# One block for experts, combine and attention with feed-forward, and the last values behind the last queries and keys

### Which function is being tuned?

```python
x = _layernorm(x + linear_attention(x))   # 8 heads, decayed state
x = _layernorm(x + experts(x))            # 8 experts, the best 2 of each token, weighted by the gate
x = _layernorm(x + topk_attention(x))     # q, k, v; the best 32 scores of each row
x = _layernorm(x + fp4_ffn(x))            # activations and weights rounded to FP4 in blocks of 16

def topk_attention(x):
    q, k, v = x @ Wq.T + bq, x @ Wk.T + bk, x @ Wv.T + bv
    scores = einsum('bqe,bke->bqk', q, k)
    vals, idx = top_k(scores, 32)
    sparse = zeros_like(scores).at[..., idx].set(vals)
    return einsum('bqk,bke->bqe', sparse / (sparse.sum(-1, keepdims=True) + 1e-10), v)
```

### What does the change do?

The expert stage, the combine and the last stage become one Block. What the ends of the two Blocks stood for is put into waits: SyncE waits for all expert stores (and for the rounding of the feed-forward's weights) ahead of its first load of answers; in the last stage TensorE waits for all q and k ahead of the first scores and for all v behind them, and GpSimd waits for q, k and v ahead of the two memsets that ScalarE's first copy of scores waits for. In the combine, the last chunk's q and k are made ahead of its v. The two PSUM banks of the scores become the last two, which the combine doesn't use. The rest of the diff is indentation, left out here.

```diff
-def stage_experts(nc, g):
+def stage_experts(nc, g, block):
...
+        g.answered = [(stored, STORED + (NS + 1) // 2 * 16), (stored1[1], NS // 2 * 16), (g.early_stored, 16 * EARLY)]
+        g.rounded = (round_step, 3 * PARTS * ROUND)
...
-        with nc.Block() as block:
...
-                pool.wait_ge(stored, STORED + (NS + 1) // 2 * 16)
-                pool.wait_ge(stored1[1], NS // 2 * 16)
-                pool.wait_ge(g.early_stored, 16 * EARLY)

-def stage_combine(nc, g):
+def stage_combine(nc, g, block):
...
-        with nc.Block() as block:
+        g.scorable, g.weighable, g.combined = (qk_free, NC * 2 * KD), (v_free, NC * 2), (x2_done, NC)
...
+            for answer in g.answered:
+                sp.wait_ge(*answer)
+            sp.wait_ge(*g.rounded)
             load_answers(0)
...
-                for c in range(NC):
-                    values(c)
-                    if c + 1 < NC:
-                        turn(c + 1)
-                    queries_and_keys(c)
+            for c in range(NC - 1):
+                values(c)
+                turn(c + 1)
+                queries_and_keys(c)
+            pe.wait_ge(x_lo_done, NC * KD)
+            queries_and_keys(NC - 1)
+            values(NC - 1)

-def stage_attention_and_ffn(nc, g):
+def stage_attention_and_ffn(nc, g, block):
...
-        score_ps = bank("score_ps", SEQ)
...
         own_ps = bank("own4_ps")
+        score_ps = bank("score_ps", SEQ)
...
-        with nc.Block() as block:
...
+            pool.wait_ge(*g.scorable)
+            pool.wait_ge(*g.weighable)
             nc.gpsimd.memset(minus_one[:, :], -1.0).then_inc(bias_set, 1)
...
+            pe.wait_ge(*g.scorable)
             score(0, 0)
             score(0, 1)
+            pe.wait_ge(*g.weighable)
             slots(one)
...
-            stage_experts(nc, g)
+            block = ctx.enter_context(nc.Block())
+            stage_experts(nc, g, block)
...
-                stage_combine(nc, g)
-                stage_attention_and_ffn(nc, g)
+                stage_combine(nc, g, block)
+                stage_attention_and_ffn(nc, g, block)
```

More of the change, by code:

```diff
@@ new lines, in _, with cut_up, cut_x, cut_h @@
+        @block.scalar
+        def _(act):
+            def cut_up(i, n):
+                if n % (NG // 2) == 0:
+                    act.wait_ge(up_in[n // (NG // 2)], i * 16 + 16)
+                nc.scalar.copy(up_hi[:, n * G:(n + 1) * G, :],
+                               up_raw[:, n * G * PIECE:(n + 1) * G * PIECE].rearrange("p (m n) -> p m n", m=G)
+                               ).then_inc(up_hi_done, 1)
+            def cut_x(i):
+                for d in range(KD):
+                    act.wait_ge(turned, i * 2 + d + 1)
+                    nc.scalar.copy(x_hi[:, d, :], turn_ps[d][:, 0:BLK]).then_inc(x_hi_done, 1)
+            def cut_h(i, n):
+                act.wait_ge(h_made, i * NG + n + 1)
+                if n == 0:
+                    act.wait_ge(y_full, i * TB)
+                nc.scalar.copy(h_hi[:, n * G:(n + 1) * G, :],
+                               up_ps[n % 2][:, :].rearrange("p (m i) -> p m i", m=G)).then_inc(h_hi_done, 1)
+            def cut_down(i):
+                act.wait_ge(down_in, i * 16 + 16)
+                nc.scalar.copy(down_hi[:, :, :], down_raw[:, :].rearrange("p (m n) -> p m n", m=NMF)
+                               ).then_inc(down_hi_done, 1)
+            def keep_x(s):
+                act.wait_ge(up_full, GROUPS + max(s * 2 - 2, 0))
+                for d in range(KD):
+                    act.wait_ge(turned, TURNS + s * 2 + d + 1)
+                    nc.scalar.copy(xT1[s % 2][:, d, :], turn_ps[d][:, 0:P]).then_inc(x1_kept, 1)
+            def single(s):
+                for half in range(2):
+                    act.wait_ge(gate_full, GROUPS + s * 2 + half + 1)
+                    act.wait_ge(gate_free, GROUPS + 2 + (s * 2 - 2 + half + 1 if s else 0))
+                    nc.scalar.activation(tanh[:, half, :], gate_ps[half][:, :], ACT.Tanh,
+                                         scale=0.5).then_inc(tanh_done, 1)
+                if s + 1 < NS:
+                    keep_x(s + 1)
+                act.wait_ge(stored, STORED)
+                if s >= 2:
+                    act.wait_ge(stored1[s % 2], (0 if s % 2 else STORED) + s // 2 * 16)
+                act.wait_ge(y_full, OUTS + s + 1)
+                nc.scalar.copy(y_out[:, s % 2, :], y_ps[s % 2][:, 0:DM]).then_inc(y_free, 1)
+            def one(i, more, first=False):
+                for n in range(NG + 1):
+                    if n < NG:
+                        act.wait_ge(gate_full, i * NG + n + 1)
+                        act.wait_ge(gate_free, i * NG + n + 1)
+                        nc.scalar.activation(tanh[:, n % 2, :], gate_ps[n % 2][:, :], ACT.Tanh,
+                                             scale=0.5).then_inc(tanh_done, 1)
+                    if n:
+                        cut_h(i, n - 1)
+                        if more:
+                            act.wait_ge(up_full, i * NG + n)
+                            cut_up(i + 1, n - 1)
+                if more:
+                    cut_x(i + 1)
+                else:
+                    keep_x(0)
+                act.wait_ge(stored, i * TB * 16)
+                for t in range(TB):
+                    act.wait_ge(y_full, i * TB + t + 1)
+                    nc.scalar.copy(y_out[:, t, :], y_ps[t][:, 0:DM]).then_inc(y_free, 1)
+                if more:
+                    cut_down(i + 1)
+            cut_up(0, 0)
+            cut_x(0)
+            for n in range(1, NG):
+                cut_up(0, n)
+            cut_down(0)
+            blocks(act, one)
+            for s in range(NS):
+                single(s)
@@ L2057, in stage_attention_and_ffn, with _, load_answers @@
-def stage_attention_and_ffn(nc, g):
+        g.scorable, g.weighable, g.combined = (qk_free, NC * 2 * KD), (v_free, NC * 2), (x2_done, NC)
+        @block.sync
+        def _(sp):
+            loads = [(w[:, :, :], src) for w, src in zip(whole, (g.Wq1T, g.Wk1T, g.Wv1T))]
+            loads += [(bq[:, :], g.bq1), (bk[:, :], g.bk1), (bv[:, :], g.bv1.partition_broadcast(P))]
+            def load_answers(c):
+                if c >= 2:
+                    sp.wait_ge(x2_done, c - 1)
+                sp.dma_start(y[:, c % 2, :, :].rearrange("p (b k) d -> p b (k d)", k=2),
+                             g.answers[c]).then_inc(answers_in[c % 2], 16)
+            for answer in g.answered:
+                sp.wait_ge(*answer)
+            sp.wait_ge(*g.rounded)
+            load_answers(0)
+            for dst, src in loads:
+                sp.dma_start(dst, src).then_inc(weights_in, 16)
+            for c in range(1, NC):
+                load_answers(c)
@@ new lines, in _, with spread @@
+        @block.gpsimd
+        def _(pool):
+            def spread(c):
+                s = c % 2
+                pool.wait_ge(var_ready, c + 1)
+                if c >= 2:
+                    pool.wait_ge(x2_done, c - 1)
+                nc.gpsimd.tensor_tensor(away[:, :], mv[:, s, :, 0], minus_one[:, :], ALU.mult).then_inc(pool_step, 1)
+                nc.gpsimd.tensor_tensor(rstd[:, s, :], vare[:, :], g.neg_half[:, 0:B],
+                                        ALU.pow).then_inc(pool_step, 1)
+                pool.wait_ge(pool_step, c * 2 + 2)
+                nc.gpsimd.tensor_tensor(shift[:, s, :], away[:, :], rstd[:, s, :], ALU.mult).then_inc(shift_done, 1)
+            nc.gpsimd.memset(minus_one[:, :], -1.0).then_inc(minus_set, 1)
+            pool.wait_ge(minus_set, 1)
+            for c in range(NC):
+                if c:
+                    pool.wait_ge(shift_done, c)
+                spread(c)
@@ new lines, in _, with add_bias, combine, rest @@
+        @block.vector
+        def _(dve):
+            steps = Steps(dve_step)
+            def add_bias(c):
+                for k in range(2):
+                    dve.wait_ge(v_full, c * 2 + k + 1)
+                    nc.vector.tensor_tensor(g.v[:, c * B + 2 * k:c * B + 2 * k + 2, :],
+                                            v_ps[k][:, :].rearrange("p (b n) -> p b n", b=2),
+                                            bv[:, :].unsqueeze(1).to_broadcast([P, 2, DM]),
+                                            ALU.add).then_inc(v_free, 1)
+            def combine(c):
+                s = c % 2
+                dve.wait_ge(answers_in[s], c // 2 * 16 + 16)
+                pre = y[:, s, 0:2 * B:2, :]
+                for b in range(B):
+                    last = nc.vector.scalar_tensor_tensor(
+                        out=pre[:, b, :], in0=y[:, s, 2 * b, :], scalar=g.share[:, c * B + b, 0:1],
+                        in1=g.rows[:, c * B + b, :], op0=ALU.mult, op1=ALU.add)
+                last.then_inc(dve_step, steps.one())
+                dve.wait_ge(dve_step, steps.value())
+                for b in range(B):
+                    last = nc.vector.scalar_tensor_tensor(
```

(226 more changed lines are left out.)

1713 lines of the change are left out of this document (684 added, 1029 removed).

### What does the profiler show before the change?

One profiled execution on the slowest core, in us unless ns is written; L12 is line 12 of the kernel. 1 busy time (PEld: TensorE's weight loads), 2 busy tenths in 40 slices (PEclk: granted clock), 3 DMA queues, 4 the chain that ended last, 5 costly groups with the idle time before them and its releaser, 6 DMA issues. The chain is left out here.

```text
span 1864.8 us, 31717 instructions
## 1 busy us (share of the span) xinstructions
PE 1740.7 (93%) x11050; PEld 1476.2 (79%) x11050; DVE 1326.8 (71%) x2976; ACT 835.1 (45%) x1457; POOL 1090.3 (58%) x877
## 2 busy tenths in 40 slices
PE   4999999999879999999999998597899999999986
PEld 3888888888879999999999998584566666666654
DVE  4566666667537666666666632767899999999973
ACT  5332333332146666666565511353444444444442
POOL 2344444554478989889898710101476667666764
PEclk9999999999989999999999999799999999999997
DMA  4001111113366566566656692410000000000000
GB/s 125 12 24 47 35 35 35 35 35 111 134 205 216 193 212 197 197 212 202 211 190 210 224 362 115 148 53 1 1 1 12 1 12 12 1 12 12 9 4 22
DMA packets 53570, 180.67 MB, mean 97 GB/s; under 512 B 7415, under 2 KB 27511, under 8 KB 38359
## 3 DMA queue, kind: packets, MB, share of 16 engines
q1 hardware_dynamic: 46982, 161.49, 26.0%
q0 software_dynamic: 6480, 17.83, 2.6%
HBM read 155.96 MB, written 24.42 MB: 97 GB/s over the span
## 5 line engine op out<-in xcount | busy, mean ns | idle before, releaser
L1770 POOL TENSOR_TENSOR up_lo<-up_raw,up_hi 128x1024 fp32r<-128x1024 f32 x120 | 284.0, 2394 | 3.9 <-ACT up_hi L1577 3.9
L1709 DVE SCALAR_TENSOR_TENSOR silu<-tanh,gate_ps 128x512 f32<-128x512 f32 x120 | 82.5, 687 | 131.2 <-ACT tanh L1623 131.2
L2413 POOL TENSOR_SCALAR hm<-hm 128x704 f32<-128x704 f32 x32 | 63.1, 1973 | 156.2 <-ACT hm L2672 156.2
L1487 PE MATMUL up_ps<-x_hi,up_hi 128*128 128x256 f32 x480 | 142.0, 296 | 8.0 <-DVE h_lo L1662 5.6
L1777 POOL TENSOR_TENSOR down_lo<-down_raw,down_hi 128x2048 fp32r<-128x2048 f32 x30 | 138.6, 4619 | 0.8
L1505 PE MATMUL y_ps<-down_hi,h_hi 128*128 128x256 f32 x480 | 138.6, 289 | 0.0
L1487 PE MATMUL gate_ps<-x_hi,up_hi 128*128 128x256 f32 x480 | 135.7, 283 | 1.5 <-DVE x_lo L1656 1.5
L1509 PE MATMUL y_ps<-down_hi,h_lo 128*128 128x256 f32 x480 | 135.9, 283 | 0.0
L1507 PE MATMUL y_ps<-down_lo,h_hi 128*128 128x256 f32 x480 | 135.6, 282 | 0.0
L1490 PE MATMUL up_ps<-x_hi,up_lo 128*128 128x256 f32 x480 | 135.2, 282 | 0.0
L1490 PE MATMUL gate_ps<-x_hi,up_lo 128*128 128x256 f32 x480 | 135.1, 281 | 0.0
(11 more groups left out here) (424 smaller groups left out, 5296.8 us busy)
## 6 DMA issues: line engine op xcount, KB each, us to landing
up_raw<-in_gupT SPq DMA_DIRECT2D x66, 1024.0 KB, 5.5
down_raw<-in_downT SPq DMA_DIRECT2D x33, 1024.0 KB, 4.9
y_back<-by_token SPq DMA_DIRECT2D x8, 1024.0 KB, 5.3
xs<-dispatch SPq DMA_DIRECT2D x30, 260.0 KB, 2.8
up_one<-in_gupT SPq DMA_DIRECT2D x6, 1024.0 KB, 7.3
xT<-in_xT SPq DMA_DIRECT2D x8, 512.0 KB, 3.6
xin<-in_x SPq DMA_DIRECT2D x8, 512.0 KB, 3.5
up_two<-in_gupT SPq DMA_DIRECT2D x4, 1024.0 KB, 7.6
```

What stands on the lines that cost most here:

```text
L1487: nc.tensor.matmul(out, up_hi[:, m, cols], x_hi[:, d, :], start=(d == 0), stop=False)
L1770: nc.gpsimd.tensor_tensor(up_lo[:, tiles, :], up_raw[:, n * G * PIECE:(n + 1) * G * PIECE].rearrange("p (m n) -> p m n", m=G), up_hi[:, ti ...
```

### What were the times without the change?

| | |
|---|---|
| time, median of 3 | 1865.11 us |
| profiled execution, its time | 1866.68 us |
| its span | 1864.8 us |
| mean granted TensorE clock | 0.978 |
| TensorE (PE) busy | 1740.7 us, 93% |
| VectorE (DVE) busy | 1326.8 us, 71% |
| ScalarE (ACT) busy | 835.1 us, 45% |
| GpSimd (POOL) busy | 1090.3 us, 58% |
| expert stage's last matmul starts, combine's first transpose starts | about 1158 us, 1184.62 us into the span |
| last stage's first matmul starts | 1263.73 us into the span |

### What happened to the run time?

Change in run time: -0.35%.

The kernel after takes 1860.30 us (median of 8 runs, 1857.78 to 1861.93), the kernel before 1866.14 us in the runs beside it (8 runs, 1864.43 to 1867.68). The ratio is 0.9965, with a 95% interval of 0.9956 to 0.9975: 5.8 us faster by the medians. The profiled executions have spans of 1864.8 us before and 1858.1 us after.

A forecast was written before the change was run, and what follows sets the result against it. The prediction held every stage's work fixed and took the standstills between stages to come off the end one for one: 5.8 + 1.0 = 6.8 us, from 1865.1 to about 1858.3 us, range 1854.0 to 1863.0 us.

The forecast's parts named there:

- The first joint: Between experts and combine, last expert store to first load of answers: SyncE waiting on the stores itself saves about 5.8 us.
- The rival that the semaphores rise only just ahead of 1168.84 us: Between experts and combine: stores' semaphores truly rise late, only about 1.3 us won, time 1863.8 us; no separate chance given.
- The second joint: Between combine and last stage, last product to first scores: q and k first and no Block's end save about 1.0 us.
- nothing after the joints should stretch: Last stage to program's end: no added time, since the stage keeps its order and only its PSUM banks change.
- rival of waits for instructions in the experts' loop: Experts' loop: changed code layout costs 0.3 us in each of 30 blocks, 9 us, ending about 1867 us; no separate chance.
- the sum of 6.8 us: Both stage boundaries together: 5.8 us plus 1.0 us saved, from 1865.1 to about 1858.3 us.

### Why was the prediction right, and where it missed?

**The main cause: GpSimd's drain behind its indirect stores no longer stands between the experts and the combine; it has moved to the end of the program, where most of it is hidden.** At the end of the experts' Block in the kernel before, GpSimd's drain took 5.69 us, from the landing of the last expert store to the meeting of the engines. In the kernel after, GpSimd's only drain behind these stores is that at the end of the program: 6.31 us in place of 0.66 us, of which 1.3 us show. From the issue of the last expert store to the first load of answers the time fell from 9.27 to 3.18 us. These 6.09 us are more than the 5.8 us by which the kernel became faster; the other two terms below nearly cancel. With the Blocks all kept and only that drain left out of the experts' Block, the gap fell to 3.58 us and the kernel took 1860.85 us against 1866.04 us, a ratio of 0.9969; the long drain, 5.96 us, then stood at the combine's end, where nobody waited for it. With the experts alone put back into a Block of their own in the kernel after, the drain of 5.69 us was back at their end, the gap was 9.38 us again and the time 1863.74 us. So what pays is neither that stages share a Block nor that engines don't meet, but that this drain comes where little or nothing waits for it.

**The first joint, forecast at 5.8 us less, gave 6.09 us.** The prediction read it from an empty stretch: the store's bytes had moved by 1162 us, its landing was put 3.1 us behind its issue, and nothing that the combine needs was outstanding until the load at 1168.84 us. That reading held, though the prediction didn't say what the time was, and so not that it could turn up elsewhere. It allowed 0.3 us from landing to load; the trace has about 0.1 us. The rival that the semaphores rise only just ahead of 1168.84 us had 1.3 us in all; the load at 3.18 us behind the store's issue refutes it. By the Trainium skill, page "DMA: Bandwidth & Descriptors", section "Why a DMA increments its semaphore by 16 and not by 1", only the full count means that all data have landed; the new waits ask for the full count of all stores, and by that rule a load released by them reads finished rows. The trace agrees, as the load follows the landing. The same page of the Trainium skill, section "Anatomy of one DMA — SWDGE (gpsimd) path", puts a DMA issued by GpSimd at about 2.0 us plus its bytes over 436 GB/s, an estimate of 2.3 us for 128 rows of 1 KB; the trace has 3.1 us from the issue, and that number decides.

**The second joint, forecast at 1.0 us less, gave 1.30 us.** The prediction took TensorE's idle time of 1.03 us between the last product of q and k and the first scores; measured from the start of the last product to the first scores, 1.42 us became 0.12 us. It named two causes, the last copy of k and the Block's end, and both had to go: without the Block's end but in the old order the distance was 1.16 us, ended by the last copy of k; in the new order but with a Block's end it was 1.33 us, held by the bias add of the last v and the meeting. Each part alone uncovers the other's wait.

**The step that failed: "nothing after the joints should stretch".** The last stage itself kept its length (597.80 us before, 598.33 us after, from the first scores to the last output store), but behind its last store the program ends 1.66 us later: 4.93 us against 3.27 us. The prediction gave as its reason that the last stage keeps its order and only its PSUM banks change; it left out that the cost at the experts' end is paid at the next Block's end instead. GpSimd's drain at the end of the program grew from 0.66 to 6.31 us, and the last meeting of the engines from 0.2 to 1.5 us with it. With the last stage alone put back into its own Block, the long drain fell to the combine's end and the program's end was 3.28 us; with the experts alone put back, it fell to their end and the program's end was 3.29 us. The other 0.3 us, the later landing of the output, stay open. That only 1.3 us of the 5.6 us more show is luck as far as the prediction goes: the other 4.3 us lie beside the last normalisation and the output's store, which the prediction didn't bring in.

The prediction's rival of waits for instructions in the experts' loop, at 9 us, didn't come: the last expert store was issued at 1158.30 us, against 1159.57 us before.

So the sum of 6.8 us was 1.0 us too large against the medians: 0.6 us were won beyond it at the joints and 1.66 us lost at the end.

### What carries over to other kernels?

Where one stage ends in DMAs issued by GpSimd and the next begins with a load of what they wrote, look for a stretch between landing and load in which no DMA moves and no engine works: a wait on the stores' semaphores by the engine that issues the load costs 0.1 us behind the landing, where the Block's end cost 6.2 us here. Most of that is had by leaving GpSimd's drain out of the one Block's end, without joining stages. Then ask where the drain goes: it came at the next Block's end in every kernel here, and it was free where GpSimd had long been idle (the combine's end) and cost 1.3 us where GpSimd worked almost to the last (the program's end). The same drain stands at the end of the linear-attention Block in all these kernels: in the kernel before it takes 5.44 us from 508.3 us, with the other engines done by 508.6 us. What taking it away there would give was not tried. At a joint where two engines still finish something, take both waits away together, and read the last microseconds of the program too: a joint won can be partly given back there.

### What did the runs show of the hardware that was not expected?

- GpSimd's drain at a Block's end took 5.44 to 6.31 us where GpSimd had issued indirect DMAs since its drain before, and 0.05 to 0.66 us where it hadn't, in all six kernels. It doesn't wait for the stores: it took 5.69 us right behind the last store's landing, 5.96 us when it came 76 us behind that store's issue, and 6.31 us at 693 us behind it. It took 5.44 us behind 66 indirect DMAs and 5.69 us behind 69; whether it goes with their number two counts don't show, nor does any row show what GpSimd does in that time.
- The meeting of the engines itself is short: at the second joint of the kernel before, where GpSimd's drain was long over, the scores began 0.30 us behind the end of the last copy of k (1263.43 to 1263.73 us).
- The view of waits named TensorE's sequencer for the last wait of 1.5 us, where GpSimd's drain ended last. Drains don't count as busy time, so they stand neither in the timeline nor in the busy shares; the rows of the Block's line show them.
- The same program reaches the same place at times some microseconds apart: the last expert store was issued at 1159.57 us in the trace of before and at 1157.40 us in the kernel that differs from it only behind that store. A difference of 1 us in one joint can be read from a trace's intervals, hardly from spans.
